# Turning the attention weights in three PSUM banks of their own, and one first count moved from ScalarE to VectorE

## The chip, the cores and the metric

The kernel runs on one core of a Trainium2 chip. The core has TensorE (PE; its weight loads are shown as PEld), VectorE (DVE), ScalarE (ACT), GpSimd (POOL) and SyncE (SP), which issues the transfers. Each engine runs its own list of instructions in order and waits for others only at semaphores. The metric is the time of one execution on the device, in microseconds, as the median of several runs.

## The reference

Two layers with layer norms in front of each part work on `x`, 4 sequences of 512 tokens with 128 features: a linear recurrence and an FFN with weights quantised to four bits, then an attention with 16 heads and a mixture of 8 experts. The change touches the attention alone:

```python
dots = jnp.einsum('bhij,hk->bkij', dots, pre_proj)
dots = jnp.where(causal[None, None], neg, dots)
top = lax.top_k(dots, SPARSE_TOPK)[0]
vk = top[..., -1:]
dots = jnp.where(dots < vk, neg, dots)
attn = jax.nn.softmax(dots, axis=-1)
attn = jnp.einsum('bhij,hk->bkij', attn, post_proj)
out = jnp.einsum('bhij,bhjd->bhid', attn, v)
```

Each row keeps the 64 largest of up to 528 scores (16 memory keys and 512 tokens, the later ones masked), and the others get no weight.

## The kernel before

The head mixing (`pre_proj`, `post_proj`) is folded into the weights beforehand, so that a loop over 4 x 16 = 64 heads (numbered `g`; `b` is the sequence and `h` the head in it) is left. It takes about 700 of the 1123 us. The 512 rows of scores of a head are four tiles `t` of 128 rows; tile `t` has `NT[t]` = 144, 272, 400 or 528 columns, since later keys are masked. Every engine has its own loop over the heads, written out in full, with a fixed order in each round; they work on different heads at one time.

The round of a head, by the names in the code:

- PE: `scores` multiplies into the banks bA and bBC, `keys` and `projected` into bE. `turn_weights` multiplies each 128 x 128 block of weights by a diagonal matrix (`spread`, the reciprocals of the row sums), which turns and scales it; the ten blocks that the mask leaves go into the three banks `bFGI`, tile column by tile column. `values` multiplies the turned blocks (`PT`, in SBUF) by the values and adds into bH over all heads of a sequence. `found` counts hits for DVE.
- DVE: `fetch` (L774) moves the scores to `Sx`, `measure` (L781, L783) estimates their size, `tally` (L790) counts, for tiles 0 and 1, how many scores reach a first threshold. `flip` (L797, L799, L803) and `nearest` (L809) look for the 64th largest score beside a threshold; `read_hits` (L816, L817), `weights` (L871, L873, L875) and `redo_missed` (L823 on, a branch that is seldom entered) settle it. `keep` (L858, L861) zeroes what is below it, and adds up the rows. `take_sum` (L866) takes bH after the 16 heads of a sequence.
- ACT: `first_tally` (L576) is the first count for tiles 2 and 3, with Sign in place of a comparison. `tally` (L584) and `count` (L592) count at a second and third threshold, `weigh` (L603) does the exponentials, `turned_copy` (L611) copies `bFGI` to `PT` in one instruction of 1280 columns, and `key_copy` (L569) and `value_copy` (L618) copy bE. `memory_copies` (L623) serves the 16 memory keys, once for each sequence.
- POOL: `second_threshold` (L1024 to L1028) and `third_threshold` (L1034, L1036) move the threshold by the counts, `shift` (L1045) subtracts it from the scores, tile 3 first, `pick_last` (L1050 to L1055) marks which of the found scores is the last, and `spread_scale` (L1064, L1068) makes `spread` and the weights of the memory keys, `mem_w`.

DVE's order in a round, where `g` is the head being finished:

```python
for g in range(-2, HEADS):
    if g > H and g % H == 1:
        take_sum(g // H - 1)
    ...
        flip(g)
        nearest(g, (3, 2))
        nearest(g, (1, 0))
        read_hits(g)
    ...
        fetch(g + 2)
        measure(g + 2)
    ...
        weights(g)
    ...
        tally(g + 2)
```

`steering` gives the constants by which a count becomes a step of the threshold; a count by Sign and a count by comparison need different ones.

## Time and profile before

| | before |
|---|---|
| three runs, us | 1125.19, 1125.42, 1127.28 (median 1125.42) |
| the profiled execution, us | 1125.19, with a span of 1123.5 |
| granted TensorE clock over the span | 0.954 of full speed |
| loop over the heads | from about 235 to 958 us |

The span runs from the first to the last instruction that the profile shows; the other 1.7 us of the execution lie around it. Times in the rows below are microseconds from the start of the span, unless marked ns. In a timeline, a line is one instruction or several alike (x4), with its start and how long it lasted; in brackets stands how long its engine sat idle before it, and who released it. In the chain of waits, each piece runs to the start of the next one, so that two pieces with the same name, one round apart, give the length of a round.

### The profile page before, as it was taken

The page shows a single profiled execution, that of the slowest core. Times are in us where ns is not written, and L with a number is a line of the kernel's source. Part 1 is how long each engine was busy: PE and PEld are TensorE (multiplying, and loading weights), DVE is VectorE, ACT ScalarE, POOL GpSimd, SP SyncE. Part 2 cuts the span into 40 slices and gives each one's busy share as a digit, 9 for nine tenths or more (in the row PEclk, how much of TensorE's full clock was granted, in tenths as well). Part 3 has the DMA queues.
Part 4 walks back from the last instruction along what each step waited for, and adds up shares of the span by engine and source line. Part 5 has one row for each costly group of instructions (what it writes and reads, how often), then busy time and mean ns, then how long its engine had stood idle before and what let it go on. Part 6 is the DMA issues. An engine that isn't in the chain of part 4 may idle for free.

```text
span 1123.5 us, 16210 instructions
## 1 busy us (share of the span) xinstructions
PE 962.9 (86%) x4177; PEld 595.9 (53%) x4177; DVE 875.1 (78%) x2862; ACT 746.0 (66%) x1947; POOL 527.8 (47%) x1183
## 2 busy tenths in 40 slices
PE   8749678768989988989898899978888788999998
PEld 4234335435666666666666566655666556533332
DVE  5958687548999997999997999998999985345344
ACT  5022112468999998999998999977999795422221
POOL 5907551026666665666665666654666553000000
PEclk8968889889999999999999999999999898899999
DMA  7000000000000000000000000000000000000000
GB/s 230 1 0 1 1 0 1 1 0 2 1 2 1 2 1 1 1 2 2 1 1 1 2 1 2 2 1 1 2 1 2 1 2 1 1 0 10 9 10 10
DMA packets 5533, 8.81 MB, mean 8 GB/s; under 512 B 1632, under 2 KB 3232, under 8 KB 5280
## 3 DMA queue, kind: packets, MB, share of 16 engines
q1 hardware_dynamic: 5408, 7.51, 2.0%
q14 instruction: 92, 0.75, 0.2%
q8 instruction: 33, 0.54, 0.2%
HBM read 6.46 MB, written 1.05 MB: 7 GB/s over the span
## 4 chain that ended last, share of the span: by engine, by line
DVE 60%; PE 25%; issue 7%; DVEq 3%; ACT 3%; POOL 1%; POOLq 1%; ACTq 0%; DMA 0%
DVE Ex L858 11%; DVE Sx L774 9%; DVE top L809 8%; DVE mixed L803 6%; DVE unread L790 3%; DVE size L783 2%; DVE away L797 2%; PE bA L462 2%; PE bBC L462 2%; DVEq L823 2%; PE bBC L463 2%; PE bH L481 2%; PE bFGI L481 2%; PE bFGI L463 2%; PE bFGI L386 2%
## 5 line engine op out<-in xcount | busy, mean ns | idle before, releaser
L386 PEld LDWEIGHTS bFGI<-spread,Ex 128*128 128x128 f32 x1280 | 154.0, 198 | 94.6 <-POOL spread L1064 93.2
L386 PE MATMUL bFGI<-spread,Ex 128*128 128x128 f32 x1280 | 165.8, 287 | 43.9 <-POOL spread L1064 42.0
L1045 POOL TENSOR_TENSOR mixed<-Sx,nthr 128x528 f32<-128x528 f32 (+3 forms) x256 | 182.8, 745 | 11.6 <-issue 11.6
L400 PE MATMUL bH<-turned 128*128 128x512 f32 (+3 forms) x512 | 153.2, 442 | 37.6 <-ACT turned L611 37.2
L584 ACT ACTIVATE unread<-Sx,nthr 128x144 bf16<-128x144 f32 (+3 forms) x256 | 143.9, 564 | 54.1 <-POOL nthr L1026 54.1
L858 DVE SCALAR_TENSOR_TENSOR Ex<-mixed,yk,Ex 128x144 f32<-128x144 f32 (+3 forms) x256 | 130.5, 566 | 38.4 <-DVE yk L875 34.2
L400 PEld LDWEIGHTS bH<-turned 128*128 128x128 f32 x512 | 92.0, 189 | 98.4 <-issue 78.1
L592 ACT ACTIVATE unread<-Sx,nthr 128x144 bf16<-128x144 f32 (+3 forms) x256 | 143.4, 565 | 0.0
L1064 POOL TENSOR_TENSOR spread<-ident,rinv 128x512 f32<-128x512 f32 x64 | 66.5, 1039 | 160.9 <-DVE rinv L861 160.9
L603 ACT ACTIVATE Ex<-Sx,nmax 128x144 f32<-128x144 f32 (+3 forms) x256 | 125.4, 562 | 0.0
L809 DVE MAX8 top<-mixed 128x8 f32<-128x528 f32 (+3 forms) x256 | 110.9, 494 | 0.0
L803 DVE TENSOR_SCALAR mixed<-mixed,flips 128x528 int32<-128x528 int32 (+3 forms) x256 | 84.2, 392 | 2.5 <-DVE flips L799 0.2
L576 ACT ACTIVATE unread<-Sx,cf 128x400 bf16<-128x400 f32 (+1 forms) x128 | 85.6, 672 | 0.2 <-POOL cf L1015 0.2
L611 ACT ACTIVATE turned<-bFGI 128x1280 f32<-128x1280 f32 x64 | 77.8, 1216 | 11.0 <-PE bFGI L386 11.0
L774 DVE CUSTOM_DVE_ANT_0 Sx<-bBC,causal 128x400 f32<-128x400 f32 (+1 forms) x128 | 76.1, 624 | 0.9 <-PE bBC L377 0.7
L358 PE MATMUL bE<-Bw,xn 128*128 128x128 f32 x512 | 75.4, 291 | 0.0
L377 PE MATMUL bBC<-Y,xn 128*128 128x512 f32 x128 | 70.7, 634 | 0.0
L358 PEld LDWEIGHTS bE<-Bw,xn 128*128 128x128 f32 x512 | 63.1, 194 | 7.7 <-issue 0.4
L351 PE MATMUL bE<-xn,AT 128*128 128x512 f32 x128 | 65.4, 593 | 0.9 <-DVE xn L711 0.9
L994 POOL TENSOR_TENSOR mixed<-wo_s,post_s 128x512 f32<-128x512 f32 x32 | 42.2, 1352 | 47.4 <-PE bH L237 47.4
L374 PE MATMUL bA<-Y,xn 128*128 128x144 f32 (+1 forms) x256 | 56.6, 344 | 2.2 <-issue 1.5
L374 PE MATMUL bBC<-Y,xn 128*128 128x400 f32 x128 | 53.7, 501 | 0.0
(282 smaller groups left out, 1851.6 us busy)
## 6 DMA issues: line engine op xcount, KB each, us to landing
xr<-in_xT SPq DMA_DIRECT2D x4, 256.0 KB, 3.8
w_s<-in_w12T SPq DMA_DIRECT2D x1, 1024.0 KB, 6.5
outT<-xc SPq DMA_DIRECT2D x4, 256.0 KB, 2.0
wq_s<-in_WqT SPq DMA_DIRECT2D x1, 512.0 KB, 4.3
wk_s<-in_WkT SPq DMA_DIRECT2D x1, 512.0 KB, 4.4
wv_s<-in_WvT SPq DMA_DIRECT2D x1, 512.0 KB, 4.7
wo_s<-in_Wo SPq DMA_DIRECT2D x1, 512.0 KB, 4.7
w_s<-in_w3T SPq DMA_DIRECT2D x1, 512.0 KB, 6.7
```

The costliest lines, as they stand in the source:

```text
L358: done = mm(bE[:, jt * P:jt * P + P], xn[:, b, jt * P:jt * P + P], Bw[:, h, :], start=True, stop=True)
L374: last = mm(scores_in[t], x_t, k[:, 0:NT[t]], start=True, stop=True)
L386: last = mm(bFGI[:, k * P:k * P + P], Ex[g % 2][:, t, a:a + P], spread[:, t, :], start=True, stop=True)
L400: last = mm(bH[:, jt * P:T], u[:, jt, :], PT[:, at:at + n], start=h + jt == 0, stop=False)
L584: last = nc.scalar.activation(unread[0][:, OFF[t]:OFF[t] + NT[t]], Sx[g % 2][:, t, 0:NT[t]], ACT.Sign, bias=nthr[g % 2][0][:, t:t + 1], ac ...
L592: last = nc.scalar.activation(unread[2][:, OFF[t]:OFF[t] + NT[t]], Sx[g % 2][:, t, 0:NT[t]], ACT.Sign, bias=nthr[g % 2][1][:, t:t + 1], ac ...
L603: nc.scalar.activation(Ex[g % 2][:, t, 0:NT[t]], Sx[g % 2][:, t, 0:NT[t]], ACT.Exp, bias=nmax[g % 2][:, t:t + 1], scale=1 / DOWN).then_inc ...
L774: V.tensor_tensor_reduce(out=Sx[g % 2][:, t, 0:NT[t]], in0=scores_in[t], in1=causal[:, W - NT[t]:W], scale=DOWN, scalar=LOW, op0=ALU.add, ...
L803: V.tensor_scalar(near[t].bitcast(I32), y[g % 2][t].bitcast(I32), flips[:, t:t + 1], None, ALU.bitwise_xor).then_inc(sem("flipped"), 1)
L809: last = V.max(top[:, t, :], near[t])
L858: V.scalar_tensor_tensor(Ex[g % 2][:, t, 0:NT[t]], y[g % 2][t], yk[:, t:t + 1], Ex[g % 2][:, t, 0:NT[t]], ALU.is_ge, ALU.mult, accum_out=r ...
L1045: Gp.tensor_tensor(y[ph][t], Sx[ph][:, t, 0:NT[t]], nthr[ph][1][:, t:t + 1].broadcast_to((P, NT[t])), ALU.add).then_inc(sem("y_ready"), 1)
```

## The change

The ten turned blocks are sorted into three groups, one for each of three separate banks: bF takes the four blocks of key tile 0, bG the three of key tile 1, and bI the three of key tiles 2 and 3. PE turns group 2 first, then 1, then 0, and signals each (`turned0` to `turned2`, in place of `turned_all`). ACT copies each group by an instruction of its own, in that order (384, 384 and 512 columns, in place of 1280), and signals each. `values` multiplies in that order too, and waits for each copy on its own; at the first head of a sequence it begins with group 0, which starts the sum. The memory keys' weights are turned, copied and multiplied in two halves. bI lies in front of bE now.

Beside that, the first count of tile 2 (400 columns) goes from ACT, where it was a Sign, to DVE, where it is a comparison; `steering` gives tile 2 the constants for that.

```diff
-TURNS = [(t, jt) for jt in range(TT) for t in range(jt, TT)]
+TURNS = [[(t, 0) for t in range(TT)], [(t, 1) for t in range(1, TT)], [(2, 2), (3, 2), (3, 3)]]
...
-        PT = turned[:, 0:3, :].rearrange("p i n -> p (i n)")[:, 0:P * len(TURNS)]
+        PT = [turned[:, i, 0:P * len(TURNS[i])] for i in range(3)]
...
+        bI = pb("bI", 512)
         bE = pb("bE", 512)
-        bFGI = pb("bFGI", 1536)
-        bF, bG, bI = (bFGI[:, 512 * i:512 * i + 512] for i in range(3))
+        bF = pb("bF", 512)
+        bG = pb("bG", 512)
...
+        turn_banks = [bF, bG, bI]
...
                 pe.wait_ge(sem("spread_ready"), g + 1)
-                for k, (t, jt) in enumerate(TURNS):
-                    a = MEM + jt * P
-                    last = mm(bFGI[:, k * P:k * P + P], Ex[g % 2][:, t, a:a + P], spread[:, t, :], start=True, stop=True)
-                last.then_inc(sem("turned_all"), 1)
+                for i in (2, 1, 0):
+                    for k, (t, jt) in enumerate(TURNS[i]):
+                        a = MEM + jt * P
+                        last = mm(turn_banks[i][:, k * P:k * P + P], Ex[g % 2][:, t, a:a + P], spread[:, t, :], start=True, stop=True)
+                    last.then_inc(sem(f"turned{i}"), 1)
...
-                pe.wait_ge(sem("pt_copied"), g + 1)
-                at = 0
-                for jt in range(TT):
-                    n = T - jt * P
-                    last = mm(bH[:, jt * P:T], u[:, jt, :], PT[:, at:at + n], start=h + jt == 0, stop=False)
-                    at += n
+                for i in (2, 1, 0) if h else (0, 1, 2):
+                    pe.wait_ge(sem(f"pt_copied{i}"), g + 1)
+                    if i < 2:
+                        last = mm(bH[:, i * P:T], u[:, i, :], PT[i], start=h + i == 0, stop=False)
+                    else:
+                        mm(bH[:, 2 * P:T], u[:, 2, :], PT[2][:, 0:2 * P], start=False, stop=False)
+                        last = mm(bH[:, 3 * P:T], u[:, 3, :], PT[2][:, 2 * P:3 * P], start=False, stop=False)
                 last.then_inc(sem("pv_done"), 1)
...
                 for i in range(2):
+                    bank = turn_banks[1 + i]
                     for t in range(TT):
-                        last = nc.tensor.transpose(bFGI[:, i * T + t * P:i * T + t * P + P], mem_w[:, t, 8 * i:8 * i + 8, :], ident[:, :])
-                last.then_inc(sem("memT_done"), 1)
-                pe.wait_ge(sem("memT_copied"), b + 1)
+                        last = nc.tensor.transpose(bank[:, t * P:t * P + P], mem_w[:, t, 8 * i:8 * i + 8, :], ident[:, :])
+                    last.then_inc(sem("memT_done"), 1)
                 for i in range(2):
+                    pe.wait_ge(sem("memT_copied"), 2 * b + i + 1)
                     last = mm(bH[:, :], Um[:, i, :], memT[:, i, :], start=False, stop=i == 1)
...
             def first_tally(g):
 
+                t = TT - 1
...
-                for t in range(2, TT):
-                    last = nc.scalar.activation(unread[1][:, OFF[t]:OFF[t] + NT[t]], Sx[g % 2][:, t, 0:NT[t]], ACT.Sign, bias=cf[g % 2][:, 0, t:t + 1],
-                                                accum_out=above[:, t:t + 1])
-                last.then_inc(sem("tallied0_last"), 1)
+                nc.scalar.activation(unread[1][:, OFF[t]:OFF[t] + NT[t]], Sx[g % 2][:, t, 0:NT[t]], ACT.Sign, bias=cf[g % 2][:, 0, t:t + 1],
+                                     accum_out=above[:, t:t + 1]).then_inc(sem("tallied0_last"), 1)
...
-            def turned_copy(g):
-
-                act.wait_ge(sem("turned_all"), g + 1)
+            def turned_copy(g, i):
+
+                act.wait_ge(sem(f"turned{i}"), g + 1)
                 if g:
                     act.wait_ge(sem("pv_done"), g)
-                nc.scalar.activation(PT, bFGI[:, 0:P * len(TURNS)], cp).then_inc(sem("pt_copied"), 1)
+                nc.scalar.activation(PT[i], turn_banks[i][:, 0:P * len(TURNS[i])], cp).then_inc(sem(f"pt_copied{i}"), 1)
...
-                act.wait_ge(sem("memT_done"), b + 1)
-                nc.scalar.activation(memT, bFGI[:, 0:2 * T].rearrange("p (i n) -> p i n", i=2), cp).then_inc(sem("memT_copied"), 1)
+                for i in range(2):
+                    act.wait_ge(sem("memT_done"), 2 * b + i + 1)
+                    nc.scalar.activation(memT[:, i, :], turn_banks[1 + i][:, :], cp).then_inc(sem("memT_copied"), 1)
...
                 if 0 <= g - 1:
-                    turned_copy(g - 1)
+                    for i in (2, 1, 0):
+                        turned_copy(g - 1, i)
...
                 dve.wait_ge(sem("thr0_ready"), g + 1)
-                for t in range(2):
+                for t in range(TT - 1):
                     last = V.tensor_scalar(unread[1][:, OFF[t]:OFF[t] + NT[t]], Sx[g % 2][:, t, 0:NT[t]], cf[g % 2][:, 0, t:t + 1], 0.0, ALU.is_ge, ALU.add,
                                            accum_out=above[:, t:t + 1])
                 last.then_inc(sem("tallied0"), 1)
...
-            if t < 2:
+            if t < TT - 1:
                 out[p, 0:3, t] = z * sigma, AIM * step - z * sigma, -step
```

POOL's and ACT's other waits for `turned_all` become waits for `turned0`, the group that PE turns last.

## Rows read from the trace of the kernel before

**Rows 1.** The chain of waits, 525 to 547 us: start us, us, what.

```profile
525.28 0.48 DVE away L797
...
535.59 0.48 DVE away L797
...
546.22 0.48 DVE away L797
```

**Rows 2.** Busy time by stretch: PE, PEld, DVE, ACT, POOL, clock, DMA, GB/s.

```profile
450.00:550.00 100.00, 91.11 (x484) 63.49 (x483) 93.16 (x363) 94.81 (x261) 63.32 (x163) 1.00 0.01 2
```

**Rows 3.** Groups of instructions by form, 300 to 900 us: busy us, mean ns.

```profile
L790 DVE TENSOR_SCALAR_CACHE_REDUCE unread<-Sx,cf 128x272 bf16<-128x272 f32 x55 | 27.1, 492 | 0.0
...
L858 DVE SCALAR_TENSOR_TENSOR Ex<-mixed,yk,Ex 128x400 f32<-128x400 f32 x54 | 34.1, 631 | 0.0
...
L569 ACT ACTIVATE Y<-bE 128x512 f32<-128x512 f32 x55 | 32.8, 597 | 0.0
```

**Rows 4.** Timeline of one head, 514 to 522 us: start us, us, what.

```profile
514.12 0.18 DVE L861 RECIPROCAL rinv<-rsum 128x4 f32<-128x4 f32 x1
...
514.38 1.04 POOL L1064 TENSOR_TENSOR spread<-ident,rinv 128x512 f32<-128x512 f32 x1 [1.89 <-DVE rinv L861]
...
514.47 0.49 DVE L790 TENSOR_SCALAR_CACHE_REDUCE unread<-Sx,cf 128x272 bf16<-128x272 f32 x1
...
514.88 0.55 DVE L797 TENSOR_TENSOR away<-over,steer_s 128x4 f32<-128x4 f32 x1
...
515.38 0.29 POOL L1068 TENSOR_TENSOR mem_w<-Ex,rinv 128x64 f32<-128x64 f32 x1
...
520.48 1.45 POOL L1045 TENSOR_TENSOR mixed<-Sx,nthr 128x400 f32<-128x400 f32 x2
...
521.10 0.28 DVE L871 TENSOR_TENSOR picked_top<-pick,top 128x32 f32<-128x32 f32 x1
...
521.64 0.31 DVE L875 TENSOR_TENSOR yk<-vk,flips 128x4 int32<-128x4 int32 x1
```

**Rows 5.** Timeline of the head that took a sum, 782 to 794 us.

```profile
782.26 0.18 DVE L861 RECIPROCAL rinv<-rsum 128x4 f32<-128x4 f32 x1
...
783.69 0.15 DVE L797 TENSOR_TENSOR away<-over,steer_s 128x4 f32<-128x4 f32 x1
...
788.52 1.45 POOL L1045 TENSOR_TENSOR mixed<-Sx,nthr 128x400 f32<-128x400 f32 x2
...
789.60 0.42 DVE L871 TENSOR_TENSOR picked_top<-pick,top 128x32 f32<-128x32 f32 x1
...
790.27 0.16 DVE L875 TENSOR_TENSOR yk<-vk,flips 128x4 int32<-128x4 int32 x1
...
793.38 0.18 DVE L861 RECIPROCAL rinv<-rsum 128x4 f32<-128x4 f32 x1
```

**Rows 6.** Timeline at the first end of a sequence, 427 to 431 us.

```profile
427.77 1.02 ACT L623 ACTIVATE turned<-bFGI 128x1024 f32<-128x1024 f32 x1 [0.86 <-PE bFGI L414]
...
428.85 1.98 PE L418 MATMUL bH<-turned,Um 128*128 128x512 f32 x4 [1.11 <-ACT turned L623]
...
430.87 0.75 DVE L866 SCALAR_TENSOR_TENSOR xr<-bH,vecs,xr 128x512 f32<-128x512 f32 x1 [4.05 <-PE bH L418]
```

**Rows 7.** Timeline at the end of the last sequence, 949 to 958 us.

```profile
949.82 1.24 ACT L611 ACTIVATE turned<-bFGI 128x1280 f32<-128x1280 f32 x1 [0.88 <-PE bFGI L386]
...
957.61 0.75 DVE L866 SCALAR_TENSOR_TENSOR xr<-bH,vecs,xr 128x512 f32<-128x512 f32 x1 [9.33 <-PE bH L418]
```

**Rows 8.** Timeline of PE at two heads, with the idle time ahead.

```profile
442.00 2.50 PE L386 MATMUL bFGI<-spread,Ex 128*128 128x128 f32 x20 [1.81 <-POOL spread L1064]
...
928.01 4.63 PE L386 MATMUL bFGI<-spread,Ex 128*128 128x128 f32 x20 [3.77 <-POOL spread L1064]
```

**Rows 9.** Busy time and clock in the stretch of the second head.

```profile
928.00:934.00 6.00, 5.99 (x28) 5.55 (x29) 4.16 (x13) 3.66 (x10) 4.19 (x12) 0.52 0.00 0
```

**Rows 10.** Who waited for whom, 250 to 950 us: us in total, times, longest.

```profile
DVE hits L816 <- PE bA L407: 5.6, 4, 1.8
```

More of the change, by code:

```diff
@@ L176, in mixed_layers_kernel @@
         bBC = pb("bBC", 1024)
+        bI = pb("bI", 512)
         bE = pb("bE", 512)
-        bFGI = pb("bFGI", 1536)
-        bF, bG, bI = (bFGI[:, 512 * i:512 * i + 512] for i in range(3))
+        bF = pb("bF", 512)
+        bG = pb("bG", 512)
         bH = pb("bH", 512)
-        quad = [bA[:, :], bBC[:, 0:512], bBC[:, 512:1024], bI]
+        quad = [bA[:, :], bBC[:, 0:512], bBC[:, 512:1024], bI[:, :]]
+        turn_banks = [bF, bG, bI]
         scores_in = [bA[:, 0:NT[0]], bA[:, OFF[1]:OFF[1] + NT[1]], bBC[:, 0:NT[2]], bBC[:, 512 - MEM:1024]]
         hits_in = bA[0:1, 512 - 2 * TT * WIN:512].rearrange("p (t k) -> p t k", t=TT)
-        octo = quad + [bE[:, :], bF, bG, bH[:, :]]
+        octo = quad + [bE[:, :], bF[:, :], bG[:, :], bH[:, :]]
         block = ctx.enter_context(nc.Block())
@@ L598, in weigh @@
                 if g >= 2:
-                    act.wait_ge(sem("turned_all"), g - 1)
+                    act.wait_ge(sem("turned0"), g - 1)
                     act.wait_ge(sem("mem_ready"), g - 1)
@@ L1062, in spread_scale @@
                 if g:
-                    pool.wait_ge(sem("turned_all"), g)
+                    pool.wait_ge(sem("turned0"), g)
                 Gp.tensor_tensor(spread[:, :, :], ident[:, :].unsqueeze(1).broadcast_to((P, TT, P)),
@@ L1066, in spread_scale @@
                 if h == 0 and b:
-                    pool.wait_ge(sem("memT_done"), b)
+                    pool.wait_ge(sem("memT_done"), 2 * b)
                 Gp.tensor_tensor(mem_w[:, :, h, :], Ex[g % 2][:, :, 0:MEM], r[:, :].unsqueeze(2).broadcast_to((P, TT, MEM)), ALU.mult).then_inc(sem("mem_ready"), 1)
```

## The prediction

> **What bounds the kernel now.** I read the busy times first, then the chain of waits in the loop over the heads, then who waits for whom, and last the timeline of single heads, instruction by instruction. In the loop three engines are busy nine tenths of the time [rows 2]: PE 91.1, DVE 93.2 and ACT 94.8 of 100 us. Busy shares can't tell which one sets the pace; the chain can. Between 500 and 560 us every piece of it is DVE's, and one round of it takes 10.31 or 10.63 us, from one `away` (L797) to the next [rows 1]. The two lengths differ by the gap at the skipped branch of L823, and over the 55 rounds that nothing disturbs the mean is 10.49. So what is added to DVE counts 60 times, and what is taken from ACT counts nothing as long as ACT is in time.
>
> The timeline of one head shows more. L797 works on four numbers and takes 0.55 us; it ends at 515.43, just after POOL's `spread` (514.38 + 1.04 = 515.42) [rows 4]. In the head that took a sum, where it came after `spread`, the same instruction took 0.15 [rows 5]. The same holds for L875, whose end, 521.95, follows that of the 272-column instruction of POOL's shift (it and the 400-column one ahead of it last from 520.48 to 520.48 + 1.45 = 521.93) [rows 4], and for L871 in the other head: 789.60 + 0.42 = 790.02 behind 788.52 + 1.45 = 789.97 [rows 5]. So a DVE instruction with two inputs in SBUF that meets a POOL instruction ends when POOL's does. What is added to DVE therefore isn't simply added to the round: it moves such meetings.
>
> **The added count on DVE.** The 272-column count has a pitch of 514.88 - 514.47 = 0.41 us [rows 4] and lasts 492 ns; a 400-column instruction of L858 lasts 631 [rows 3], 0.14 more than that. So the count of tile 2 takes 0.41 + 0.14 = 0.55 us of DVE. Bounds: 0.41, as if 128 columns more were free, and 0.63, the duration of L858's. Nothing leaves DVE.
>
> Followed through a round: L797 would start at 514.88 + 0.55 = 515.43, when `spread` is over; it then takes 0.15, or waits for `mem_w` (L1068), which ends at 515.67 [rows 4]. So it ends 0.15 to 0.25 us later than now, not 0.55. But the next meeting gives it back. The head that took a sum is a rehearsal of it: there DVE ended L797 at 783.84, 1.58 us after the start of L861, and in the changed kernel it does so 515.58 to 515.69 less 514.12, that is 1.46 to 1.57, after. That head then missed its place at L871: it started 7.34 us after L861 where the other head starts 6.98 after, met the next, 272-column, instruction of POOL's shift, and ended with it. L875 started 8.01 us after L861 (790.27 - 782.26), against 7.52 (521.64 - 514.12) [rows 4, 5]. That is 0.49 us, and since both instants are ends of POOL instructions, it should be the same 0.49 in every head, wherever between about 0.1 and 0.7 the added work lies. I take 0.49 per round.
>
> The Trainium skill ("SBUF — State Buffer", section "SBUF: two separate sides") has it that VectorE and GpSimd share one pair of ports, which a GpSimd instruction, or a VectorE one with two SBUF inputs, holds for its whole length while the other is blocked. The meetings above agree. Read for L797 alone the rule speaks for a small loss, 0.15 to 0.25 per round, since the new count has one input and would run inside the wait; read for the whole round it gives the 0.49.
>
> How many rounds: 64 counts are added. The first two lie in the start of the loop, the last one lies before the head whose hits wait for PE. Two others lie before such waits as well: DVE waits there for PE's hits 4 times, up to 1.8 us [rows 10], one of them at the start of the loop and one before the last head but one. Two more lie before a wait for the end of a sequence (below). The third such end, at 783 us, has no wait, and counts about 0.4. That leaves 64 - 2 - 1 - 2 - 2 - 1 = 56 rounds of 0.49 = 27.4, and 0.4: **+27.8 us**.
>
> **The count taken from ACT, and the three copies.** ACT loses a pass of 400 columns, some 0.6 us, and gains two instruction starts: 1280 columns take 1.24 [rows 7] and 512 take 0.60 [rows 3], so a column costs 0.64 / 768 = 0.83 ns and a start 0.17 us. Net -0.3 us per head, all of it beside DVE's chain. What hides it is DVE; if ACT were the pace, the loop would gain 0.3 x 60 = 18 us, which is a rival's matter. At the start of the loop POOL waits for ACT's count of tile 3; that comes a pass earlier: -0.6 us.
>
> **Copies and `values` in three steps.** PE starts `values` when the first 384 columns are copied, about 0.49 us after ACT begins and not 1.24, so PE is done 0.7 earlier. Inside the loop PE then waits longer for the next `spread`: worth nothing. The order of the groups, the split semaphores and the banks' places change no amount of work.
>
> **The ends of the sequences.** At the first, DVE sits 4.05 us until bH is complete, and the second is like it. The chain there is ACT's copy (1.02 us), then PE's four instructions (1.98), then DVE [rows 6]. In halves, the second half's copy (0.6) hides behind the first product, and only one product (1.0) follows it; from the end of the turns, 3.1 us become 2.1. PE arrives 0.7 earlier, and ACT, which had a pass of `first_tally` ahead of the copy, is free in time. I take 1.8 of the possible 1.0 to 2.2. The added count falls inside what is left of the wait. Two ends: **-3.6 us**.
>
> **The end of the loop.** It runs over PE and ACT [rows 7]: the last copy of 1280 columns (1.24) stands alone between turning and `values`; in the new order only bank 0's copy is left, and it runs under the products of the other two: -1.4. The memory keys in halves: -1.0. One head earlier a late copy delays ACT's last count by 0.6. Together **-3.0 us**.
>
> **The sum.** 27.8 - 0.6 - 3.6 - 3.0 = +20.6. Against the profiled execution, 1125.19 (which is 0.23 under the median of the three), that gives 1145.8; I say **1146 us**. What misses still happen in the branch of L823 (three heads) stays as it is, since the threshold of tile 2 is the same number by another count.
>
> **Rivals.**
>
> - *The waits of DVE swallow most of it* (15%). L797's wait hides 0.3 to 0.4 of the 0.55, and L871 doesn't lose its place. For it: the wait is there in every head [rows 4]. Against it: the late head lost its place [rows 5]. Then a round grows by 0.15 to 0.25, say 0.2: 57 x 0.15 to 0.25, less the 7.2 us of the other terms, is +1.4 to +7.1: 1127 to 1132 us.
> - *All of it and more* (15%). The meetings hide nothing, or L871 or L875 meets one more instruction, or the longer of the two gaps at L823 comes in all heads (0.13 us more per round on the mean: 10.63 against 10.49). 57 x (0.55 to 0.7) - 7.2 = +24 to +33: 1149 to 1158.
> - *PE's clock* (5%). PE will idle longer before each `spread`. After 1.81 us of idle it still ran at full speed (2.50 us for a turn), after 3.77 it took 4.63 [rows 8], at a granted clock of 0.52 over that stretch [rows 9], 1.2 GHz. I expect idle of about 1.5 us, so no. If the turns of 20 heads more ran slow, each would cost DVE some 1.3 us, as it waits 1.8 now and would be 0.5 later itself: 1172.
> - *Faster* (4%). The gap before `keep` (L858), which is all the idle time that DVE has in an ordinary head, some 0.5 us, would not be the branch but a wait for ACT or PE; the earlier work of both would close it and pay for DVE's 0.49, and the gains of 7.2 us stay: 1118. It decides as soon as the gap shrinks by 0.37 in all rounds (57 x 0.37 = 21). Against it: the gap has just two sizes, which make the rounds of 10.31 and 10.63 [rows 1], and a wait for another engine would spread.
> - *No change to be seen* (3%). Waits hide all but 0.12 of a round; 1123 to 1127.
>
> **How the numbers follow.** My forecast, one POOL instruction lost per round, has 58%, with 1140 to 1152 as its own range (the gap at L823 by half its spread, the ends of the sequences by 2 us each way). The five rivals have the rest. The range 1128 to 1157 leaves out the clock, the faster case, no change and the tails of the first two rivals, about 16%. A measurement of this kernel tells 0.2%, 2.3 us, from nothing. Faster 4%, same 3%, slower 93%.
>
> **What would show it.** In the changed profile: L790 with 64 instructions more, of 400 columns and about 0.63 us; in the chain still only DVE within the loop, a round of 10.80 or 11.11 us; L797 at 0.15 to 0.27 us in place of 0.55; L871 at about 0.4 in place of 0.28, ending with POOL's 272-column shift; L875 starting 8.0 us after L861; ACT's busy share down by about a twentieth; three L611-like copies per head, of 0.49, 0.49 and 0.60; DVE's wait for bH at the first two ends near 1.7 us. It would be wrong if a round stayed under 10.6, if ACT or PE turned up in the chain, or if PE's turns took 4.6 us more often than in three heads.

## The result, and the profile after

| | before | after |
|---|---|---|
| median of three runs, us | 1125.42 | 1144.14 (1143.85 to 1145.03) |
| ratio, with its 95% interval | | 1.0164 (1.0141 to 1.0186) |
| the profiled execution, us | 1125.19, span 1123.5 | 1146.44, span 1144.7 |
| granted TensorE clock over the span | 0.954 | 0.951 |

The change costs 18.7 us between the medians and 21.2 us between the two profiled executions. The forecast was 1146 us, +20.6 against the profiled execution. The rows below are from the profiled executions.

In the kernel after, L797 is L803, L790 is L796, L861 is L867, L871 is L877, L875 is L881, L858 is L864, and POOL's L1045, L1064 and L1068 are L1051, L1070 and L1074.

The table of windows of the kernel after, 450 to 550 us, with the columns of [rows 2]:

```profile
450.00:550.00 100.00, 85.00 (x461) 60.56 (x460) 91.96 (x366) 85.35 (x248) 59.87 (x155) 1.00 0.01 2
```

DVE is now the only engine of the loop that is busy nine tenths of the time; PE and ACT have fallen from 91 and 95 to 85 each. They were not needed for the pace and now wait more.

The timeline of one head of the kernel after, from `rinv` (L867) of one head to that of the next (three stretches of it, to be held against [rows 4]):

```profile
522.61 0.18 DVE L867 RECIPROCAL rinv<-rsum 128x4 f32<-128x4 f32 x1
522.87 1.04 POOL L1070 TENSOR_TENSOR spread<-ident,rinv 128x512 f32<-128x512 f32 x1 [2.92 <-DVE rinv L867]
523.38 0.62 DVE L796 TENSOR_SCALAR_CACHE_REDUCE unread<-Sx,cf 128x400 bf16<-128x400 f32 x1
523.87 0.29 POOL L1074 TENSOR_TENSOR mem_w<-Ex,rinv 128x64 f32<-128x64 f32 x1
523.93 0.25 DVE L803 TENSOR_TENSOR away<-over,steer_s 128x4 f32<-128x4 f32 x1
523.96 0.94 PE L389 MATMUL bI<-spread,Ex 128*128 128x128 f32 x6 [1.81 <-POOL spread L1070]
...
529.68 0.64 POOL L1051 TENSOR_TENSOR mixed<-Sx,nthr 128x272 f32<-128x272 f32 x1
...
529.94 0.43 DVE L877 TENSOR_TENSOR picked_top<-pick,top 128x32 f32<-128x32 f32 x1
...
530.62 0.16 DVE L881 TENSOR_TENSOR yk<-vk,flips 128x4 int32<-128x4 int32 x1
...
531.64 0.37 DVE L864 SCALAR_TENSOR_TENSOR Ex<-mixed,yk,Ex 128x144 f32<-128x144 f32 x1 [0.86 <-DVE yk L881]
...
533.72 0.18 DVE L867 RECIPROCAL rinv<-rsum 128x4 f32<-128x4 f32 x1
```

L803 lasts 0.25 us where it lasted 0.55: POOL's `spread` was over (522.87 + 1.04 = 523.91) and `mem_w` (to 524.16) is met instead. L877 begins 7.33 us after L867, at 529.94, and there POOL's 272-column shift is under way. It ends at 530.37, 0.05 after it (529.68 + 0.64 = 530.32). L881 begins 8.01 us after L867, in nearly every ordinary head; it was 7.52.

The 0.49 us arise in three steps. L803 ends 1.57 us after L867 (523.93 + 0.25 - 522.61) where it ended 1.31 after (514.88 + 0.55 - 514.12): 0.26 of the 0.55 are not hidden. The last of the four instructions of `flip` is longer than before, 381 ns in place of 291. These are its groups, 300 to 900 us, in the kernel before and in the kernel after (columns as in [rows 3]):

```profile
L803 DVE TENSOR_SCALAR mixed<-mixed,flips 128x144 int32<-128x144 int32 x55 | 16.0, 291 | 0.0
```

```profile
L809 DVE TENSOR_SCALAR mixed<-mixed,flips 128x144 int32<-128x144 int32 x53 | 20.2, 381 | 0.0
```

So L877 begins 0.35 us late (7.33 against 6.98), and its own length of 0.43 against 0.28 makes it 0.49.

The chain of waits of the kernel after between 450 and 500 us; two of its lines, which begin two rounds that follow each other:

```profile
469.39 0.18 DVE away L803
480.19 0.18 DVE away L803
```

A round takes 10.80 us, or 11.11 in other stretches, against 10.31 or 10.63 [rows 1]. In this stretch every piece is DVE's. Over the whole span the page says something else:

```profile
DVE 28%; PE 23%; issue 22%; POOL 14%; ACT 6%; POOLq 5%; DVEq 1%; ACTq 0%; DMA 0%
```

Before, DVE had 60% of it. In much of the loop this chain goes through POOL, with pieces of "issue" of 2.6 to 2.9 us. Those pieces are no work. They are the time for which POOL waits for DVE's `rinv`, which the list of waits between 250 and 965 us shows (releaser, sum, how often, longest):

```profile
POOL spread L1070 <- DVE rinv L867: 191.0, 63, 8.3
ACT unread L588 <- POOL nthr L1032: 111.9, 62, 7.2
DVE hits L822 <- PE bA L411: 4.1, 4, 1.4
DVE xr L872 <- PE bH L423: 2.6, 2, 1.3
```

DVE's waits for other engines are 4.1 and 2.6 us (its pause ahead of `keep` stands behind its own `yk`); POOL's and ACT's for DVE are 191.0 and, by way of POOL, 111.9.

The ends of the sequences and of the loop, from timelines of the kernel after (the first against [rows 6], the second against [rows 7]):

```profile
433.81 0.59 ACT L628 ACTIVATE turned<-bI 128x512 f32<-128x512 f32 x1
433.97 1.98 PE L423 MATMUL bH<-turned,Um 128*128 128x512 f32 x4 [0.25 <-ACT turned L628]
435.99 0.75 DVE L872 SCALAR_TENSOR_TENSOR xr<-bH,vecs,xr 128x512 f32<-128x512 f32 x1 [1.29 <-PE bH L423]
...
978.76 0.75 DVE L872 SCALAR_TENSOR_TENSOR xr<-bH,vecs,xr 128x512 f32<-128x512 f32 x1 [6.81 <-PE bH L423]
```

PE now starts its products at 433.97, while the second half is still being copied (433.81 + 0.59 = 434.40). DVE waits 1.29 us in place of 4.05 at the first end, and 6.81 in place of 9.33 at the end of the loop.

The whole difference, stage by stage, by the starts of `away` in the two traces:

| stretch | before, us | after, us | difference |
|---|---|---|---|
| up to the first `away` | 246.76 | 247.32 | +0.56 |
| 51 ordinary rounds (mean) | 10.507 | 10.954 | +22.8 |
| the first round, and the second behind the third end | 22.10 | 22.18 | +0.1 |
| rounds with a waiting sequence end, 2 | 15.43 each | 13.16 each | -4.5 |
| the round after each, 2 | 9.88 each | 10.74 each | +1.7 |
| third sequence end | 16.62 | 17.15 | +0.5 |
| 4 rounds next to misses | 55.48 | 57.43 | +2.0 |
| from the last `away` but one to the last `take_sum` | 30.18 | 28.23 | -2.0 |
| the rest | 165.89 | 165.94 | +0.1 |

### The profile page after: what moved, and what is told of

Its sections match the earlier page's. It is cut to its first block, busy times and chain, and to the rows that moved or that the text cites. A ratio compares the mean times of both kernels' runs of the same rounds, so it can differ in the third digit from the quotient of the medians.

```text
span 1144.7 us, 16468 instructions
## 1 busy us (share of the span) xinstructions
PE 952.9 (83%) x4177; PEld 596.3 (52%) x4177; DVE 896.5 (78%) x2990; ACT 709.6 (62%) x1951; POOL 522.5 (46%) x1183
## 4 chain that ended last, share of the span: by engine, by line
DVE 28%; PE 23%; issue 22%; POOL 14%; ACT 6%; POOLq 5%; DVEq 1%; ACTq 0%; DMA 0%
POOL mixed L1051 6%; POOL spread L1070 4%; DVE Ex L864 4%; DVE Sx L780 3%; DVE top L815 2%; DVE mixed L809 2%; PE bA L467 2%; PE bBC L467 2%; DVE unread L796 2%; PE bBC L468 2%; PE bH L486 2%; PE bG L486 2%; PE bI L468 2%; POOL pick L1061 1%; ACT Ex L607 1%
## 5 line engine op out<-in xcount | busy, mean ns | idle before, releaser
L1051 POOL TENSOR_TENSOR mixed<-Sx,nthr 128x528 f32<-128x528 f32 (+3 forms) x256 | 182.8, 746 | 11.6 <-issue 11.6
L864 DVE SCALAR_TENSOR_TENSOR Ex<-mixed,yk,Ex 128x144 f32<-128x144 f32 (+3 forms) x256 | 130.5, 566 | 46.1 <-DVE yk L881 41.9
L389 PE MATMUL bI<-spread,Ex 128*128 128x128 f32 x384 | 62.6, 302 | 115.7 <-POOL spread L1070 115.7
L1070 POOL TENSOR_TENSOR spread<-ident,rinv 128x512 f32<-128x512 f32 x64 | 66.5, 1039 | 197.6 <-DVE rinv L867 197.6
L389 PEld LDWEIGHTS bI<-spread,Ex 128*128 128x128 f32 x384 | 50.5, 199 | 167.7 <-POOL spread L1070 166.3
L402 PE MATMUL bH<-turned 128*128 128x512 f32 (+1 forms) x256 | 106.9, 540 | 0.7 <-ACT turned L615 0.7
L809 DVE TENSOR_SCALAR mixed<-mixed,flips 128x528 int32<-128x528 int32 (+3 forms) x256 | 92.1, 419 | 2.5 <-DVE flips L805 0.3
L796 DVE TENSOR_SCALAR_CACHE_REDUCE unread<-Sx,cf 128x144 bf16<-128x144 f32 (+2 forms) x192 | 83.2, 483 | 6.6 <-POOL cf L1021 6.6
L389 PE MATMUL bF<-spread,Ex 128*128 128x128 f32 x512 | 71.1, 284 | 0.0
L389 PEld LDWEIGHTS bF<-spread,Ex 128*128 128x128 f32 x512 | 66.0, 202 | 0.0
L389 PE MATMUL bG<-spread,Ex 128*128 128x128 f32 x384 | 56.6, 286 | 0.0
```

The lines of the kernel that those rows point to most:

```text
L389: last = mm(turn_banks[i][:, k * P:k * P + P], Ex[g % 2][:, t, a:a + P], spread[:, t, :], start=True, stop=True)
L402: last = mm(bH[:, i * P:T], u[:, i, :], PT[i], start=h + i == 0, stop=False)
L809: V.tensor_scalar(near[t].bitcast(I32), y[g % 2][t].bitcast(I32), flips[:, t:t + 1], None, ALU.bitwise_xor).then_inc(sem("flipped"), 1)
L864: V.scalar_tensor_tensor(Ex[g % 2][:, t, 0:NT[t]], y[g % 2][t], yk[:, t:t + 1], Ex[g % 2][:, t, 0:NT[t]], ALU.is_ge, ALU.mult, accum_out=r ...
L1051: Gp.tensor_tensor(y[ph][t], Sx[ph][:, t, 0:NT[t]], nthr[ph][1][:, t:t + 1].broadcast_to((P, NT[t])), ALU.add).then_inc(sem("y_ready"), 1)
L1070: Gp.tensor_tensor(spread[:, :, :], ident[:, :].unsqueeze(1).broadcast_to((P, TT, P)), r[:, :].unsqueeze(2).broadcast_to((P, TT, P)), ALU. ...
```

## Experiments

In all of them the theory (A) is close to the forecast's: DVE sets the pace, the added work itself costs nothing as long as L871 keeps its place ahead of the next POOL instruction, and once it has lost it a round pays 0.49 us. The forecast itself had any work between about 0.1 and 0.7 us lose that place. Each kernel was run beside the kernel before on the same chip, and the ratio is to that one. "Round" is the mean of the ordinary rounds in its profiled execution.

### The count alone

The kernel before, with tile 2's first count on DVE and the 1280-column copy as it was:

```diff
-                for t in range(2, TT):          # ACT first_tally
+                for t in range(TT - 1, TT):
-                for t in range(2):              # DVE tally
+                for t in range(TT - 1):
-            if t < 2:                           # steering
+            if t < TT - 1:
```

> The kernel before, with nothing changed but the first count of tile 2, which goes from ACT to DVE. Theory A (VectorE sets the pace, and its instructions with two inputs end with GpSimd's when they meet; the added 0.55 us make L871 meet a later GpSimd instruction): a round grows by 0.49 us, 28 us in all, less 2 us at the ends of sequences and at the start, where ACT is a pass earlier: 1151 us, with L797 at 0.25 and L871 at 0.42 us. Theory B (the added work simply adds, 0.55 us a round): 1155 us, L797 stays at 0.55 us. Theory C (the 19 us come from the copies in three steps, and the count is hidden): 1125 us.

Measured: 1152.39 us (1151.15 to 1153.82), before 1124.86; ratio 1.0237 (1.0209 to 1.0265); round 10.968. Its timeline:

```profile
525.83 0.25 DVE L797 TENSOR_TENSOR away<-over,steer_s 128x4 f32<-128x4 f32 x1
...
531.84 0.42 DVE L871 TENSOR_TENSOR picked_top<-pick,top 128x32 f32<-128x32 f32 x1
```

The two instructions have the lengths of the kernel after, so the loss in the round belongs to the count alone. A sequence end takes 14.77 us in place of 15.43, without any change to the copies.

### The three copies alone

The kernel after, with tile 2's first count given back to ACT (the same three edits the other way round).

> The changed kernel with the first count of tile 2 back on ACT: three banks, three copies, halves for the memory keys. Theory A: only the ends of the sequences (1.8 us each at two) and the end of the loop (some 3 us) gain, rounds stay at 10.31 or 10.63 us: 1118 us. Theory C: it is this part that costs: 1144 us. A third view (PE or ACT set the pace in part of the heads, so that an earlier start of the products helps in every round): under 1110 us.

Measured: 1120.95 us (1117.22 to 1122.60, nine runs); ratio 0.9958 (0.9942 to 0.9973); round 10.544; a sequence end 14.13 us. L804 (`away`) lasts 0.55 and L878 0.28 again, as before. It is 3 us more than the 1118 expected. The copies are a small gain at the ends of the sequences and of the loop, and nothing in an ordinary round; single rounds are longer, up to 11.61 us, which makes the mean. The two halves come to 1.0237 x 0.9958 = 1.0194, against 1.0164 for the whole. These 3 us are no more than the three intervals allow together. At the two ends the whole gains 2.27 us each, where the halves alone give 0.66 and 1.30; that is 0.6 of the 3.

### More work on DVE, none taken from ACT

Two kernels, both the kernel before with a second, unused count on DVE ahead of its own ones. Its result goes to spare buffers; ACT keeps its first counts. One counts tile 1 (272 columns), the other tile 2 (400 columns).

```diff
                 dve.wait_ge(sem("thr0_ready"), g + 1)
+                V.tensor_scalar(spare[:, 0:NT[1]], Sx[g % 2][:, 1, 0:NT[1]], cf[g % 2][:, 0, 1:2], 0.0, ALU.is_ge, ALU.add,
+                                accum_out=spare_sum[:, :])
                 for t in range(2):
```

> The kernel before, with one more count on DVE ahead of its first counts in each head: 272 columns of tile 1, 0.41 us, its result unused. Theory A: L797 starts 0.41 us later but still ends just after spread, as it does now, so nothing is lost: 1125 to 1127 us, L797 at about 0.14 us. Theory B: 57 rounds of 0.41 us, 1149 us.

> The kernel before, with one more count on DVE in each head: 400 columns of tile 2, 0.55 us, its result unused; ACT keeps its own count of that tile. Theory A: 0.14 us more than in the case of 272 columns cost 0.49 us a round, since L871 loses its place: 1153 us, 27 more than there. Theory B: 1157 us, 8 more than there. If taking the pass from ACT mattered by itself, this would be slower than the kernel with the count moved by more than 3 us.

Measured with 272 columns: 1128.82 us (1123.23 to 1129.49, ten runs), before 1124.86; ratio 1.0026 (1.0010 to 1.0042); round 10.498, where the kernel before has 10.507. Measured with 400 columns: 1152.56 us (1152.06 to 1153.82); ratio 1.0243 (1.0217 to 1.0269); round 10.954. First the timeline with 272 columns, then that with 400:

```profile
525.03 0.18 DVE L865 RECIPROCAL rinv<-rsum 128x4 f32<-128x4 f32 x1
...
526.22 0.16 DVE L801 TENSOR_TENSOR away<-over,steer_s 128x4 f32<-128x4 f32 x1
...
532.02 0.28 DVE L875 TENSOR_TENSOR picked_top<-pick,top 128x32 f32<-128x32 f32 x1
532.55 0.31 DVE L879 TENSOR_TENSOR yk<-vk,flips 128x4 int32<-128x4 int32 x1
```

```profile
534.92 0.18 DVE L865 RECIPROCAL rinv<-rsum 128x4 f32<-128x4 f32 x1
...
536.24 0.25 DVE L801 TENSOR_TENSOR away<-over,steer_s 128x4 f32<-128x4 f32 x1
...
542.25 0.42 DVE L875 TENSOR_TENSOR picked_top<-pick,top 128x32 f32<-128x32 f32 x1
542.93 0.16 DVE L879 TENSOR_TENSOR yk<-vk,flips 128x4 int32<-128x4 int32 x1
```

This pair decides. 64 counts of 0.41 us are 26 us of DVE's work, and they cost 4.0 us by the medians and 2.9 by the ratio, where 2 at most were expected: `away` shrinks from 0.55 to 0.16, L875 keeps its length of 0.28, and L879 starts 532.55 - 525.03 = 7.52 us after L865, as in [rows 4]. In the profiled executions 1.7 us of the difference lie ahead of the last `take_sum` and 2.1 behind it, where no count was added. The 128 columns more, some 0.14 us a head or 9 us in all, cost 24: L875 lasts 0.42 and L879 starts 8.01 after. The step lies between 0.41 and 0.55 us of added work.

The traces also say where it begins. `spread` ends 515.42 - 514.12 = 1.30 us after the reciprocal's start in the kernel before [rows 4]. With 272 columns `away` starts 1.19 after it, inside `spread`, and ends 1.35 after, where it ended 1.31; with 400 it starts 1.32 after, behind `spread`, and ends 1.57 after. By the start of L875 the first kernel has lost nothing (6.99, and 6.98 before), the second 0.35 (7.33). So most of the 0.49 is lost before L875's own place is, and the meeting there adds the last 0.14. Why `away` lasts 0.25 behind `spread` was not tried by itself; its end falls with that of `mem_w`.

The rival that every added microsecond is paid for is out, since it wanted 1149 for the first kernel. And the kernel in which ACT was relieved (1152.39) is no faster than the one in which it wasn't (1152.56): while DVE leads, what leaves ACT is worth nothing.

### The place of `picked_top`

What part of the loss sits at L877 should go when L877 is moved out of the shift's way. The kernel after, with `picked_top` and `vk` moved up, right behind `read_hits` and ahead of `fetch`:

```diff
-            def weights(g):
+            def settle(g):
                 dve.wait_ge(sem("topped"), 2 * g + 2)
                 V.tensor_tensor(picked_top[:, :, :], pick[:, :, 0:WIN], top[:, :, :], ALU.mult).then_inc(sem("top_picked"), 1)
                 dve.wait_ge(sem("top_picked"), g + 1)
                 V.tensor_reduce(vk[:, :], picked_top[:, :, :], AX.X, ALU.add).then_inc(sem("vk_ready"), 1)
+
+            def weights(g):
                 dve.wait_ge(sem("vk_ready"), g + 1)
...
                     read_hits(g)
+                    settle(g)
```

> The changed kernel with L871 and L873 (picking the last score) moved ahead of the fetch of the scores, where GpSimd's shift isn't yet running; the same instructions, in another place on DVE. Theory A (the meeting at L871 is what makes the loss of 0.49 us a round): the picking takes 0.43 us of DVE there, and L875 starts 7.33 + 0.43 = 7.76 us after L861 in place of 8.01, 0.25 us less in 56 rounds: 1130 us. Theory B (the added 0.55 us simply add, meetings don't matter): 1144 us.

Measured: 1107.63 us (1105.52 to 1111.99), before 1124.97; ratio 0.9847 (0.9817 to 0.9878); round 10.313. The direction was right, the size not: 36.5 us less than the kernel after, where 14 were expected. Its timeline:

```profile
532.36 0.17 DVE L877 TENSOR_TENSOR picked_top<-pick,top 128x32 f32<-128x32 f32 x1
...
535.02 0.41 DVE L884 TENSOR_TENSOR yk<-vk,flips 128x4 int32<-128x4 int32 x1
```

L884 starts 7.71 us after L867, 0.30 earlier than L881 in the kernel after; 0.25 was expected of the move. The rest is the gap ahead of `keep`. Two chains of waits show it, first of the kernel after, behind its `yk` of 508.39, then of this one (DVEq is DVE's sequencer, here at the branch of `redo_missed`):

```profile
508.47 0.30 DVEq L829
...
508.87 0.48 issue
...
509.41 2.05 DVE Ex L864 x8
```

```profile
534.63 0.30 DVEq L829
...
535.04 0.40 DVE yk L884
535.46 2.06 DVE Ex L864 x8
```

In the kernel after, the branch's instructions come behind `yk`, and half a microsecond of "issue" follows them; from the start of L881 to that of L864 it is 0.71 or 1.03 us (531.64 - 530.62 = 1.02 above). In the changed one no wait on a fresh result stands ahead of them, and they run at 534.63 to 535.04, while `measure` is still at work (to 535.10 by its timeline); from L884 to L864 it is 0.44 or 0.55 us (535.46 in the chain less 535.02 = 0.44). That is 0.3 to 0.5 us a round, which the expectation had as fixed.

### The same move with the count on ACT

The three copies alone, with the same move:

> Three banks and three copies, the count of tile 2 on ACT, and L871 and L873 moved ahead of the fetch. Theory A: L875 starts 6.98 + 0.43 = 7.41 us after L861 in place of 7.52, 0.11 us less a round, 6 us less than without the move: 1115 us. Theory B: 1121 us, as without it.

Measured: 1104.84 us (1103.15 to 1105.26), before 1124.97; ratio 0.9814 (0.9798 to 0.9831); round 10.223, and 10.20 in most heads. That is 10 us less than expected, again mostly by the gap at the branch. Its timeline:

```profile
516.52 0.18 DVE L868 RECIPROCAL rinv<-rsum 128x4 f32<-128x4 f32 x1
...
523.89 0.22 DVE L885 TENSOR_TENSOR yk<-vk,flips 128x4 int32<-128x4 int32 x1
```

Here `yk` starts 523.89 - 516.52 = 7.37 us after the reciprocal, and 7.71 in the kernel with the count on DVE. With L877 out of the shift's way, 0.34 of the 0.49 us remain. L877's place accounts for the other 0.15.

And the kernel before, with nothing but the move:

> The kernel before with L871 and L873 moved, nothing else. One copy in place of three gives ACT 0.1 us less work in a round; the ends of the sequences gain nothing. Theory A: ACT sets the pace at about 10.1 us a round, 1125 less 0.37 in 57 rounds: 1104 us. If the move pays only together with the copies: 1125 us.

Measured: 1105.65 us (1100.95 to 1107.71), before 1126.79; ratio 0.9797 (0.9768 to 0.9826); round 10.141, as expected of this one. So the move pays without the copies. In the chain of waits of the first of the two, between 500 and 512 us, ACT appears, here with one whole round of 511.21 - 501.01 = 10.20 us:

```profile
501.01 1.23 ACT turned L616 x3
...
511.21 1.23 ACT turned L616 x3
```

The window of 450 to 550 us of the same kernel, with the columns of [rows 2]:

```profile
450.00:550.00 100.00, 92.46 (x485) 64.47 (x484) 96.34 (x372) 97.09 (x283) 70.88 (x165) 1.00 0.01 2
```

With the move made, DVE is quick enough for ACT to set the pace (ACT busy 97.09 here, and 97.41 in the same window of the kernel before with the move), and now two instruction starts more on ACT cost a little in the round: 10.20 with three copies against 10.12 in most heads with one. What is taken from ACT has a value only here.

### POOL's `spread` in two instructions

If DVE waits for the end of one POOL instruction, a shorter one should let it go earlier. `spread` in two instructions of 256 columns:

```diff
-                Gp.tensor_tensor(spread[:, :, :], ...)
+                for i in (0, 2):
+                    last = Gp.tensor_tensor(spread[:, i:i + 2, :], ...)     # ident and r cut to two tiles alike
```

> The kernel before, with POOL's spread in two instructions of 256 columns in place of one of 512. Theory A: L797 gets in between the two and lasts about 0.1 us in place of 0.55, L803 starts some 0.2 us earlier, but L871 then waits that much longer for the end of the same GpSimd instruction: rounds stay at 10.31 or 10.63 us, 1125 us within 3. If only L797's wait counted and no later meeting took it back: 57 x 0.2 = 11 us less, 1114 us.

Measured on the kernel before: 1140.59 us (1138.88 to 1142.82), before 1124.97; ratio 1.0135 (1.0114 to 1.0156); round 10.730. The expectation was wrong. Its timeline:

```profile
529.86 0.16 DVE L797 TENSOR_TENSOR away<-over,steer_s 128x4 f32<-128x4 f32 x1
530.05 0.51 DVE L799 TENSOR_SCALAR flips<-away 128x4 int32<-128x4 int32 x1
...
535.70 0.85 POOL L1045 TENSOR_TENSOR mixed<-Sx,nthr 128x400 f32<-128x400 f32 x1
535.98 0.62 DVE L871 TENSOR_TENSOR picked_top<-pick,top 128x32 f32<-128x32 f32 x1
```

L797 is let go (0.16), and the next instruction, L799, meets the second half: 0.51. A half takes 0.61 us, so the two take 0.18 more than the 1.04 of the whole. POOL's shift is late by 0.25, and DVE's L871 waits for its shift: it ends (536.60) with the 400-column instruction (536.55). L875 starts 7.76 us after L861 in place of 7.52, and 0.24 x 57 = 14 us is the loss. A delay of POOL of 0.25 us was handed to DVE in full, by a meeting that POOL's busy share of 63 [rows 2] doesn't show.

> Three banks and three copies, the count on ACT, L871 and L873 moved, and spread in two instructions. Theory A: with the picking out of the way, the 0.2 us gained at L797 stay: a round 0.3 us shorter than now, 18 us, and the 4 to 7 us of the ends: 1101 us. Theory B: 1121 us. If ACT, which has 9.7 us of work a round, takes over as the pace: 1105 to 1110 us.

With the three copies and the move: 1120.66 us (1120.31 to 1121.27); ratio 0.9960 (0.9946 to 0.9974); round 10.509, 16 us more than without the split. That expectation failed as well, with `picked_top` already out of the way of the shift. Here another instruction hands the delay on: between 300 and 420 us DVE's `hits` waits in all 12 heads for PE's `found`, which waits for POOL's `pick`, 3.1 us in all or 0.26 a head; without the split it waits once, for 0.2 us.

### Another tile for DVE

If the step lies between 0.41 and 0.55 us, a smaller exchange keeps the place. The kernel after, but ACT has tiles 0 and 3 and DVE tiles 1 and 2, so that DVE gives 144 columns for 400 (625 - 332 = 293 ns more than before):

```diff
-                t = TT - 1                      # ACT first_tally
+                for t in (0, TT - 1):
...
-                for t in range(TT - 1):         # DVE tally
+                for t in range(1, TT - 1):
-            if t < TT - 1:                      # steering
+            if 0 < t < TT - 1:
```

> The changed kernel, but ACT makes the first count of tile 0 (144 columns) as well as that of tile 3, so that DVE counts tiles 1 and 2, 0.29 us more than in the kernel before. Theory A: L797 still starts before spread ends, so L871 keeps its place and rounds are 10.31 or 10.63 us: 1121 us, as with the copies alone. Theory B (added work adds): 0.29 us in 57 rounds, 1137 us.

Measured: 1120.41 us (1118.19 to 1122.64), before 1126.79; ratio 0.9938 (0.9918 to 0.9958); round 10.512. Its timeline:

```profile
533.64 0.28 DVE L804 TENSOR_TENSOR away<-over,steer_s 128x4 f32<-128x4 f32 x1
...
539.61 0.27 DVE L878 TENSOR_TENSOR picked_top<-pick,top 128x32 f32<-128x32 f32 x1
```

`away` starts inside `spread`, L878 keeps its place (7.00 us after L868, 0.27 long), and DVE's 0.29 us more are free, while the 0.55 of the kernel after cost 24.

> The same, and L871 and L873 moved ahead of the fetch. With the count of tile 2 on ACT and the picking moved, ACT set the pace at 10.20 us a round; here ACT has 0.2 us less (144 columns in place of 400), and DVE's added 0.29 us lie in the wait for spread: 10.0 us a round, 1093 us. If DVE sets the pace again: 1105 us or more.

With the move added: 1099.53 us (1098.72 to 1101.24); ratio 0.9762 (0.9740 to 0.9783); round 10.115. That is the fastest kernel of all, 44.6 us under the kernel after and 27.3 under the kernel before beside it. It missed its expectation of 1093 by 6.5 us. Its window of 450 to 550 us, with the columns of [rows 2]:

```profile
450.00:550.00 100.00, 93.12 (x498) 65.71 (x497) 98.03 (x379) 96.29 (x288) 68.52 (x170) 1.00 0.01 2
```

DVE (98.03) and ACT (96.29) are both nearly full in this window, and the chain is mostly DVE's. Where ACT led, the round was 10.12 with one copy and 10.20 with three; here it is 10.11. So the exchange wins back what three copies cost ACT in the round. The rest of the gain on the kernel before with the move lies at the ends of the sequences (13.65 us each in place of 15.43 and 15.77) and of the loop.

## Why the prediction was right, and where it was off

**DVE sets the pace, and what leaves ACT is worth nothing: shown.** The count moved from ACT to DVE (1152.39) and the same count merely added on DVE (1152.56) are equal.

**The loss is a matter of meetings, not of work: shown.** 0.29 and 0.41 us more cost nothing in a round, 0.55 costs the whole 0.49; and the instants named for this kernel came out (L803 at 0.25, forecast 0.15 to 0.27; L877 at 0.42, forecast about 0.4, ending with the 272-column shift; L881 8.01 us after L867, forecast 8.0; rounds of 10.80 and 11.11). The single late head of the kernel before [rows 5] had shown the whole of it. The kernel has no semaphore between the instructions that meet, so engines here wait for each other at more than semaphores; such a wait stands in the trace as a longer instruction. The Trainium skill ("SBUF — State Buffer", section "SBUF: two separate sides") has VectorE and GpSimd wait for each other at a shared pair of ports, for a whole instruction. By that rule the meetings at L803 and L877 are expected, and the ends within 0.05 us of POOL's agree. L799 in the kernel with the split `spread` is a case beside it: it has one input, four numbers wide, and lasted 0.51 us.

**That L871 is where the place is lost: true of 0.15 of the 0.49.** The prediction put the step at L871 and took L871's late start from the late head without asking where it came from. By the traces 0.26 are lost at L797, which starts behind `spread`, 0.09 by L871's start, most of it in the last instruction of `flip`, and 0.14 at L871. With L871 moved, 0.34 stayed.

**"The same 0.49 in every head, wherever between about 0.1 and 0.7 the added work lies": wrong.** With 0.29 and with 0.41 us there is no loss. The step comes where L797 would start behind `spread`: 515.42 - 514.88 = 0.54 us of added work by [rows 4], and the new count has 0.55. In the kernel after, L803 starts 0.02 us behind the end of `spread` (523.93 and 523.91). The prediction worked out these instants (515.43 against 515.42) but did not see that the whole loss hangs on them. At its own lower bound for the count, 0.41 us, a round would have lost nothing, and the kernel would have come out no slower than the one before. That the count fell on the dear side by so little is luck.

**The new count at 0.55 us: right within its bounds.** The kernel after has a row of its own for it (columns: name, shape, count, busy us, mean ns, idle before):

```profile
L796 DVE TENSOR_SCALAR_CACHE_REDUCE unread<-Sx,cf 128x400 bf16<-128x400 f32 x54 | 33.7, 625 | 0.0
```

Its duration is the 0.63 of the upper bound, and its pitch to L803 is 0.55 (523.93 - 523.38).

**The 0.49 per round: right in kind, a little large on the mean.** Each of the two lengths grew by 0.48 to 0.49, but the long one came less often: by the means, (10.507 - 10.31) / 0.32 = 62% of rounds before and (10.954 - 10.80) / 0.31 = 50% after. The mean grew by 0.447. (The prediction's mean of 10.49 over 55 rounds is a little low against 10.507 over 51; only a rival's price rests on it.) The ordinary rounds give +22.8, the four next to misses +2.0, the two after the sequence ends +1.7, the third end +0.5 and the two rounds left +0.1, together +27.1 where the term was +27.8. With -4.5 for the two ends, -2.0 for the end of the loop, +0.6 ahead of the first `away` and +0.1 for the rest, that is the 21.2 between the two spans, up to rounding.

**The ends of the sequences: mis-sized when taken alone.** Forecast -1.8 each, measured -2.27 (15.43 to 13.16), and DVE's wait came to 1.29 us where 1.7 was forecast. But the round behind each of them takes back 0.86 (9.88 to 10.74), where an ordinary one pays 0.45. For the pair the forecast's -1.8 + 0.49 = -1.31 stands against -2.27 + 0.86 = -1.41.

**The start of the loop: a gain that was not there.** Forecast -0.6, for ACT's count of tile 3 coming a pass earlier. Two timelines show why it is nothing. First the kernel before, whose first fetch starts at 231.65, then the kernel after, where it starts at 232.21:

```profile
238.39 0.60 ACT L569 ACTIVATE Y<-bE 128x512 f32<-128x512 f32 x1 [2.00 <-PE bE L351]
```

```profile
238.95 0.60 ACT L574 ACTIVATE Y<-bE 128x512 f32<-128x512 f32 x1 [2.62 <-PE bE L353]
```

Counted from the first fetch, POOL's threshold comes only 0.22 us earlier (4.66 in place of 4.88), since it now waits for DVE's added count. And ACT can't use it: its next count stands behind the key copy, which waits for PE and comes 6.74 us after the first fetch in both. From the first fetch to the first `away` it is 15.11 us in both (246.76 - 231.65 and 247.32 - 232.21). The +0.56 of the table lies ahead of the first fetch. Among the other kernels here the first `away` comes anywhere from 244.37 to 247.57.

**The end of the loop: mis-sized.** Forecast -3.0, measured -1.95. DVE's last wait shrank by 2.52 (9.33 to 6.81), about the 2.4 forecast for `values` and the memory keys. The difference of 0.57 between that and the stretch's -1.95 was not separated. With the copies alone the same stretch is 27.29 us, 2.89 less than before, so the forecast's 3.0 holds for them; what the count takes back of it is open. One thing differs there: PE's turns of the last head but one run slow in the kernel after (4.13 us from 961.07) and not with the copies alone.

**ACT's relief: mis-sized, without effect.** Forecast -0.3 us per head; the pages say 746.0 before and 709.6 after, which is 0.57. The two groups by which the first count of tile 2 stands in the kernel before:

```profile
L576 ACT ACTIVATE unread<-Sx,cf 128x400 bf16<-128x400 f32 x54 | 33.4, 618 | 0.0
...
L576 ACT ACTIVATION_READ_ACCUMULATOR unread<-Sx,cf 128x1 f32 x110 | 21.2, 192 | 0.0
```

A pass that sums is two instructions, 618 + 192 = 810 ns, and the second had been left out. In the window of 450 to 550 us ACT's busy share fell by a tenth, where a twentieth was named. The copies cost what was said (in the kernel after, 581 ns for 512 columns and about 470 for each 384, together 1.52 against 1.215 us).

**PE's idle time: right, and the clock a little worse than said.** Ahead of an ordinary head's turns PE sat idle 0.15 or 0.47 us before and 1.50 or 1.81 after, where 1.5 was forecast, and the turns still ran at full clock (six in 0.94 us above). But the turns of five heads are slow, from 4.04 to 4.64 us, where it was three. They come after longer idle, 2.55 to 7.24 us; between 961.0 and 965.2 us the granted clock was 0.59, most of it the 1.2 GHz level. The sign "more often than in three heads" came up at two more, not at the rival's twenty, and what these two cost DVE lies within the small rows of the table.

**The sign that the chain holds only DVE: wrong as a sign.** It held in single stretches; over the span the chain goes through POOL and "issue". The pace was DVE's all the same, as DVE's waits for others (4.1 and 2.6 us) and the pair of kernels with the unused count say.

The rivals: "swallows most" is refuted for this count by the rounds of 10.80 and 11.11, though not for one of 0.41 us; "all and more" by the same two lengths of the round, the faster case by the gap at the branch, which didn't shrink here. It did shrink, by 0.3 to 0.5 us, once the waits ahead of it were moved.

## What to carry to other kernels

Where two engines meet at the same instants in every round, added work is neither free nor paid in proportion: find the first meeting that the added work would move, and ask how far it is from the edge (here L797 stood 0.54 us ahead of the end of `spread`; 0.41 us more were free, 0.55 cost 0.49 us a round). Then follow the delay through the later meetings, since each can add to it: 0.26 us had become 0.49 six microseconds on. One head of the old trace that was late for another reason shows what the change will do to all of them. And before work is taken from an engine, make sure that the engine leads: the exchange of tile 2 for tile 0, worth next to nothing where DVE led (1120.41 against 1120.95), is worth 5 us once the waiting instruction stands elsewhere (1099.53 against 1104.84).

## What was not expected of the hardware

- The gap that DVE shows at the skipped branch has two sizes, 0.71 and 1.03 us from `yk` to `keep`, in runs of heads; which is taken, and why, was not tried. With no wait on a fresh result ahead of the branch, it is 0.44 or 0.55 us, and the branch's instructions run under the work before them.
- An instruction of GpSimd that is cut in two costs 0.18 us more in all (2 x 0.61 against 1.04), and DVE paid 0.24 us a round for it.
- DVE's instruction L799, one input of four numbers, lasted 0.51 us beside a `spread` half, against 0.17 in the timeline of the kernel after. The last instruction of `flip`, also with one input, lasted 381 ns in the kernel after and 291 before.
